# First attention of a two-layer adaLN network: the value product is moved behind the sum over tokens

### What does this kernel compute?

```python
h = _layernorm(x, axis=-1) * (1 + ca) + sa
x = x + ga * _L0_attn_ref(h, ...)

qkv = (x @ Wqkv).reshape(Bb, Nn, 3, H, D).transpose(2, 0, 3, 1, 4)     # H = 16 heads of D = 16
q, k, v = (qkv[0], qkv[1], qkv[2])
gates = jax.nn.sigmoid(x @ Wg + bg)
q = jax.nn.elu(q * gates) + 1.0
k = jax.nn.elu(k * gates) + 1.0
kv = jnp.einsum('bhnd,bhne->bhde', k, v)
qkv_out = jnp.einsum('bhnd,bhde->bhne', q, kv)
k_sum = k.sum(axis=2)
normalizer = jnp.einsum('bhnd,bhd->bhn', q, k_sum)[..., None]
out = qkv_out / (normalizer + 1e-08)
return out.transpose(0, 2, 1, 3).reshape(Bb, Nn, Cc) @ Wp + bp
```

### Which lines change?

- Values are no longer made for each tile. The keys are multiplied with the normalised rows `xn` (before modulation) and summed over all tokens of the batch in bank 7; after the last group the sum is scaled (`kxT`) and multiplied once with the value weights.
- What the shift `sa` contributes is a rank-one term: the shift times the value weights (`shift_kv`, four products in the first half) times the sum of the keys, which VectorE accumulates while it writes `kT`.
- The transposes of the previous half's keys stand directly behind the gate product, ahead of q and k.
- VectorE normalises the next group's rows at the beginning of the second half, ahead of the gated products. The statistics stay where they were.
- ScalarE's copies of v are gone; a few VectorE operations at the end of the batch are new.

```diff
...
         kT = sb("kT", [P, 2, GN], on=l0)
         qT = sb("qT", [P, K, N], on=l0)
         k_tok = sb("k_tok", [P, 2, GT, P], on=l0)
-        v_tok = sb("v_tok", [P, 2, GT, K, P + 2], on=l0)
+        kxT = sb("kxT", [P, K, C], on=l0)
+        shift_wide = sb("shift_wide", [P, K, P], on=l0)
+        shift_kv = sb("shift_kv", [P, K, P], on=l0)
+        k_parts, k_sum = sb("k_parts", [P, K, GB], on=l0), sb("k_sum", [P, K], on=l0)
         head_mask = sb("head_mask", [P, P], on=l0)
         head_of = sb("head_of", [P, HC], on=l0)
         kv_ext = sb("kv_ext", [P, K, P + HC], on=l0)
...
+        KV_STEPS = 9
...
                         nc.scalar.activation(th[:], bank[4][:], ACT.Tanh, scale=0.5, bias=gate_bias[:, c:c + 1]).then_inc(th_made, 1)
                         if c or i:
                             turned_k(g - 1 + c, 1 - c)
-                        act.wait_ge(v_ready, K * g + c + 1)
-                        nc.scalar.activation(v_tok[:, u, 2 * c:2 * c + 2, :, 0:P], bank[5][:].rearrange("p (a k c) -> p a k c", a=2, k=K), ACT.Copy).then_inc(v_made, 1)
                         act.wait_ge(min_made, K * g + c + 1)
                         nc.scalar.activation(mqk[:], mqk[:], ACT.Exp).then_inc(exp_made, 1)
                         if b == 0 and c == 0 and i in ROWS_AT:
...
                     if i < GB - 1:
                         modulate(b, 0, 0, 2 * GB * b + i + 1, 1 - u)
                 turned_k(GB * (b + 1) - 1, 1)
+                act.wait_ge(kv_added, b + 1)
+                for k in range(K):
+                    nc.scalar.activation(kxT[:, k], bank[7][:, k * C:(k + 1) * C], ACT.Copy, scale=mod_col[:, 0, 1, k, b:b + 1]).then_inc(kx_made, 1)
                 if b == 0:
                     act.wait_ge(mod_step, 4)
                 for s in range(SLOTS):
...
                     dve.wait_ge(w_loaded, 48)
                     nc.vector.tensor_scalar(gate_bias[:], gate_bias[:], 0.5, None, ALU.mult).then_inc(w_scaled, 1)
                     nc.vector.tensor_scalar(wqkv[:, :, 0:2 * C], wqkv[:, :, 0:2 * C], 0.5, None, ALU.mult).then_inc(w_scaled, 1)
+                nc.vector.tensor_copy(shift_wide[:], mod_col[:, 0, 0, :, b:b + 1].to_broadcast([P, K, P])).then_inc(kvx_made, 1)
                 for i in range(GB):
                     g, u = GB * b + i, i % 2
                     for c in range(K):
...
                         elif b:
                             take_digit(0, h - 1, bank[0][:, 0:3])
                             next_round(0, h - 1)
+                        if c and i < GB - 1:
+                            dve.wait_ge(gate_ready, K * g + c + 1)
+                            ln_apply(tiles_of(g + 1), [xn[:, 1 - u, j] for j in range(GT)], n + i + 1)
                         dve.wait_ge(th_made, K * g + c + 1)
                         dve.wait_ge(qk_ready, K * g + c + 1)
                         for a in range(2):
...
                             if b == 0 and i < 2:
                                 dve.wait_ge(x_loaded[i + 1], 16)
                             ln_stats(tiles_of(g + 1), n + i + 1)
-                        elif i < GB - 1:
-                            ln_apply(tiles_of(g + 1), [xn[:, 1 - u, j] for j in range(GT)], n + i + 1)
                         if b == 0 and i == GB - 1 and c == 1:
                             copy_columns(0, 2, 4, 1, bank[0])
                         if b:
                             next_round(0, h)
                         dve.wait_ge(exp_made, K * g + c + 1)
 
-                        nc.vector.scalar_tensor_tensor(kT[:, c], uqk[:, 1], 0.0, mqk[:, 1], ALU.max, ALU.add).then_inc(qkp_made, 1)
+                        nc.vector.scalar_tensor_tensor(kT[:, c], uqk[:, 1], 0.0, mqk[:, 1], ALU.max, ALU.add, accum_out=k_parts[:, c, i:i + 1]).then_inc(qkp_made, 1)
                         nc.vector.scalar_tensor_tensor(qT[:, c, i * GN:(i + 1) * GN], uqk[:, 0], 0.0, mqk[:, 0], ALU.max, ALU.add).then_inc(qkp_made, 1)
                         dve.wait_ge(qkp_made, 2 * (K * g + c + 1))
+                        if (i, c) == (0, 1):
+                            dve.wait_ge(kx_ready, 2 * b + 1)
+                            nc.vector.tensor_tensor(shift_kv[:], bank[5][:, 0:K * P].rearrange("p (k c) -> p k c", k=K),
+                                                    head_mask[:].rearrange("p (o c) -> p o c", o=1).to_broadcast([P, K, P]), ALU.mult).then_inc(kvx_made, 1)
                         if b == 0 and (i, c) == (GB - 2, 1):
                             finish_rows(0, mag[:])
                         if b == 0 and (i, c) == (GB - 1, 0):
...
                         if b and c == 0:
                             add_output_bias(g)
                 n += GB
-                dve.wait_ge(kv_added, b + 1)
+                mask = head_mask[:].rearrange("p (o c) -> p o c", o=1).to_broadcast([P, K, P])
+                from_bank = bank[5][:, 0:K * P].rearrange("p (k c) -> p k c", k=K)
+                nc.vector.tensor_reduce(k_sum[:], k_parts[:], AX.X, ALU.add).then_inc(kvx_made, 1)
+                dve.wait_ge(kvx_made, KV_STEPS * b + 3)
                 for c in range(K):
-                    kv = bank[7][:, c * (P + 2):(c + 1) * (P + 2)]
-                    nc.vector.tensor_tensor(kv_ext[:, c, 0:P], kv[:, 0:P], head_mask[:], ALU.mult).then_inc(kvx_made, 1)
-                    nc.vector.tensor_scalar(kv_ext[:, c, P:P + HC], head_of[:], kv[:, P:P + 1], None, ALU.mult).then_inc(kvx_made, 1)
+                    nc.vector.tensor_scalar(kv_ext[:, c, P:P + HC], head_of[:], k_sum[:, c:c + 1], None, ALU.mult).then_inc(kvx_made, 1)
+                    nc.vector.tensor_scalar(shift_kv[:, c], shift_kv[:, c], k_sum[:, c:c + 1], None, ALU.mult).then_inc(kvx_made, 1)
+                dve.wait_ge(kx_ready, 2 * (b + 1))
+                nc.vector.tensor_tensor(kv_ext[:, :, 0:P], from_bank, mask, ALU.mult).then_inc(kvx_made, 1)
+                dve.wait_ge(kvx_made, KV_STEPS * b + 8)
+                nc.vector.tensor_tensor(kv_ext[:, :, 0:P], kv_ext[:, :, 0:P], shift_kv[:], ALU.add).then_inc(kvx_made, 1)
                 dve.wait_ge(bias_added, GB * (b + 1))
                 for s in range(SLOTS):
                     if s < TB:
...
                     turn(n, 0)
                     pe.wait_ge(mod_step, 2)
                     pe.wait_ge(w_loaded, 48)
-                nc.tensor.matmul(bank[7][:, 0:K * (P + 2)], zeros[0:1, :], wg[0:1].rearrange("p k c -> p (k c)")[:, 0:K * (P + 2)], start=True, stop=True, skip_group_check=True)
+                nc.tensor.matmul(bank[7][:], zeros[0:1, :], wg[0:1].rearrange("p k c -> p (k c)"), start=True, stop=True, skip_group_check=True)
                 if b:
                     turn(n, 0)
 
...
                         last = nc.tensor.transpose(bank[6][:, j * P:(j + 1) * P], kT[:, c, j * P:(j + 1) * P], ident[:])
                     last.then_inc(kt_ready, 1)
 
-                def add_kv(g, c, u, end):
+                def add_kx(g, c, u, end):
                     pe.wait_ge(kt_made, K * g + c + 1)
-                    pe.wait_ge(v_made, K * (g + 1))
-                    for j in range(GT):
-                        last = nc.tensor.matmul(bank[7][:, c * (P + 2):(c + 1) * (P + 2)], k_tok[:, c, j], v_tok[:, u, j, c],
-                                                start=False, stop=j == GT - 1, skip_group_check=True)
+                    for k in range(K):
+                        for j in range(GT):
+                            last = nc.tensor.matmul(bank[7][:, k * C + c * P:k * C + (c + 1) * P], xn[:, u, j, k * P:(k + 1) * P], k_tok[:, c, j],
+                                                    start=False, stop=j == GT - 1, skip_group_check=True)
                     if end:
                         last.then_inc(kv_added, 1)
 
...
                                 last = nc.tensor.matmul(bank[to][:], w, hT[:, u, k], start=k == 0, stop=k == K - 1)
                             if what != 1:
                                 last.then_inc(gate_ready if what == 0 else qk_ready, 1)
+                            if what == 0 and (c or i):
+                                turn_k(g - 1 + c, 1 - c)
                             if b and what != 1:
                                 p = 2 * (K * i + c) + what // 2
                                 if p == 0:
...
                                 else:
                                     sum_counts(0, p - 1, bank[0][:, 0:3])
 
-                        if c or i:
-                            turn_k(g - 1 + c, 1 - c)
-                        wait(pe, v_made, K * g + c)
-                        for j in (2 * c, 2 * c + 1):
-                            for k in range(K):
-                                last = nc.tensor.matmul(bank[5][:, (j % 2) * C:(j % 2 + 1) * C], hT[:, u, k, j * P:(j + 1) * P],
-                                                        wqkv[:, k, 2 * C:3 * C], start=k == 0, stop=k == K - 1)
-                        last.then_inc(v_ready, 1)
+                        if c + i == 0:
```

(31 more changed lines are left out.)

### What does the profiler show before the change?

The page is one execution under the profiler, slowest core; times in us unless marked ns, Lnnn a source line. Parts: engine busy times, 40 slices in busy tenths (PEclk is TensorE's granted clock), DMA queues, the critical chain, the costliest instruction groups (busy, mean ns, idle before and its releaser), DMA issues.

```text
span 1393.4 us, 23976 instructions
## 1 busy us (share of the span) xinstructions
PE 1280.0 (92%) x7884; PEld 1064.6 (76%) x7885; DVE 840.6 (60%) x2524; ACT 597.0 (43%) x1366; POOL 401.5 (29%) x322
## 2 busy tenths in 40 slices
PE   7989889878999999999998999999973599999996
PEld 4557545668999999999995566666662599999995
DVE  5467387876787767666654277777668433333332
ACT  3332223236777977877862333222210323322231
POOL 1000000012665655655543011111001133333332
PEclk9999799988999999999999999999986799999998
DMA  7001300024544544543644100000005666555650
GB/s 253 0 0 61 124 1 1 31 88 129 134 119 115 134 118 117 137 130 99 178 106 145 53 16 31 31 31 30 31 16 179 233 186 186 172 172 180 186 156 7
DMA packets 84211, 143.42 MB, mean 103 GB/s; under 512 B 13648, under 2 KB 69568, under 8 KB 77984
## 3 DMA queue, kind: packets, MB, share of 16 engines
q1 hardware_dynamic: 63328, 115.95, 23.9%
q0 software_dynamic: 20800, 26.44, 10.7%
HBM read 112.79 MB, written 30.49 MB: 103 GB/s over the span
## 4 chain that ended last, share of the span: by engine, by line
PE 70%; issue 23%; DVE 3%; ACT 2%; POOL 1%; DMA 1%; POOLq 0%; DVEq 0%; SPq 0%; ACTq 0%
PE bank L1938 13%; PE bank L1885 13%; PE bank L2133 10%; PE bank L2156 10%; PE bank L1994 6%; PE bank L2088 2%; PE bank L2003 2%; PE bank L2010 2%; PE bank L2092 2%; PE bank L1998 2%; PE bank L1868 1%; PE bank L1876 1%; PE bank L2054 1%; PE bank L2094 1%; PE bank L2064 1%
## 5 line engine op out<-in xcount | busy, mean ns | idle before, releaser
L592 POOL TENSOR_TENSOR rstd<-var_eps,half 128x4 f32<-128x4 f32 x48 | 57.2, 1191 | 564.1 <-DVE var_eps L1017 564.1
L655 POOL DMA_INDIRECT acc_dram<-y_out,put_tok x80 | 141.0, 1762 | 165.4 <-DVE y_out L1321 153.5
L1364 DVE TENSOR_TENSOR hid_lo<-hid,hid_hi 128x258 fp32r<-128x258 f32 (+1 forms) x256 | 109.3, 427 | 129.2 <-ACT hid L843 127.2
L925 ACT ACTIVATE o_midT<-bank,o_b 128x128 f32<-128x128 f32 x312 | 85.2, 382 | 203.0 <-DVE o_b L1616 189.4
L839 ACT ACTIVATE hid_hi<-bank,b_now 128x258 fp32r<-128x258 f32 (+1 forms) x256 | 123.5, 482 | 90.2 <-PE bank L1938 87.0
L1938 PE MATMUL bank<-pT_hi,w_hi 128*128 128x256 f32 (+1 forms) x512 | 150.7, 294 | 4.0 <-DVE pT_lo L1293 2.4
L1885 PE MATMUL bank<-hid_hi,w_hi 128*128 128x256 f32 (+1 forms) x512 | 147.3, 288 | 0.0
L2133 PE MATMUL bank<-oT,w_now 128*128 128x128 f32 x1248 | 147.0, 277 | 0.0
L1938 PE MATMUL bank<-pT_hi,w_lo 128*128 128x256 f32 (+1 forms) x512 | 146.0, 285 | 0.0
L1938 PE MATMUL bank<-pT_lo,w_hi 128*128 128x256 f32 (+1 forms) x512 | 145.6, 284 | 0.0
L1885 PE MATMUL bank<-hid_lo,w_hi 128*128 128x256 f32 (+1 forms) x512 | 144.7, 283 | 0.0
(11 more groups left out here) (288 smaller groups left out, 2529.1 us busy)
## 6 DMA issues: line engine op xcount, KB each, us to landing
w_now<-ew_in SPq DMA_DIRECT2D x39, 1024.0 KB, 6.4
w_raw<-L_ffn_w_in SPq DMA_DIRECT2D x32, 1024.0 KB, 5.1
e_w<-ew_in SPq DMA_DIRECT2D x8, 1024.0 KB, 10.3
feat_dram<-feat_n SPq DMA_DIRECT2D x8, 514.0 KB, 3.3
norm_dram<-xn SPq DMA_DIRECT2D x8, 512.0 KB, 3.0
acc_dram<-X SPq DMA_DIRECT2D x8, 512.0 KB, 4.1
y_dram<-X SPq DMA_DIRECT2D x8, 512.0 KB, 3.0
X<-L_attn_x_in SPq DMA_DIRECT2D x1, 2048.0 KB, 17.6
```

What stands on the lines that cost most here:

```text
L655: nc.gpsimd.indirect_dma_start(out=acc_dram, out_offset=rows_at(put_tok, q, j), in_=y_out[0:n, q % 2, j], in_offset=None, bounds_check=B * ...
L925: nc.scalar.activation(o_midT[:, u, m], bank[1 + m // 2][:, (m % 2) * P:(m % 2 + 1) * P], ACT.Relu, bias=o_b1[:, u, m:m + 1]).then_inc(o_m ...
L1364: nc.vector.tensor_tensor(hid_lo[:, m, 0:n], hid[:, m % 4, 0:n], hid_hi[:, m, 0:n].bitcast(f32), ALU.subtract).then_inc(hid_lo_made, 1)
```

### How long did it take before?

| | before |
| --- | --- |
| median of 3 runs | 1396.44 us (1394.33 to 1396.63) |
| profiled execution, its own time | 1395.16 us |
| span of its profile | 1393.4 us |
| TensorE, VectorE, ScalarE, GpSimd busy | 1280.0, 840.6, 597.0, 401.5 us |
| granted TensorE clock, mean | 0.954 |

### Did it help?

| | before | after |
| --- | --- | --- |
| median | 1395.88 us (4 runs, 1394.33 to 1396.63) | 1412.55 us (4 runs, 1404.96 to 1417.16) |
| profiled execution, its own time | 1395.16 us | 1404.96 us |
| span of its profile | 1393.4 us | 1403.2 us |

The account below looks back on a forecast made before the run. The prediction took TensorE to bound batch 0 and VectorE to be as tight in batch 1. Batch 0 -5, batch 1 groups +6 and -1, tails +6 gave +6 us, shaded to +5: 1401.5 us, range 1391 to 1409.

Parts of the forecast that it names:

- a gain of 5 us before its tail: Batch 0, limited by TensorE: seven v products and two row waits leave, smaller additions come; about 5 us gained.
- Each half loses 0.75 us of TensorE work: Token-group loops: v product of 1.89 us removed per half, key sum about 1.0 us longer; about 0.75 us less.
- Batch 1: a group goes from 20.9 to 22.9 us: Batch 1 loop: normalisation delays VectorE's gated product 1.4 us, second half adds 0.6; three groups +6, last gains about 1.
- The wait of the row transposes for the digit: Batch 1, second half: row transposes still wait for a search digit, with no v product or key transpose to fill it.
- Tails: about 3 us more each: End of each batch: key sum 1.0 us longer, then two copies, four products, two VectorE operations; twice 3 is +6.
- The sum: Whole kernel: -5 + 6 - 1 + 6 = +6 us, shaded to +5, 1401.5 us.
- The other side: VectorE absorbs the normalisation, 1392 us: Batch 1: TensorE limits there too, also gaining 5 us before its tail; about 1392 us; faster by over 0.2% had 0.27.

### Why was the prediction right in direction and wrong in size?

The forecast was 1401.5 us, 1391 to 1409, slower by 5; the median is 1412.55, slower by 16.7. The direction was right and the size was not, and batch 0, forecast as a gain of 5 us before its tail, gave 1.3 us in the better of two profiled executions of the changed kernel (1404.96 us) and lost 2.5 us in the other (1415.99 us).

**The main cause of the outcome.** The v product, 1.89 us, that each second half of a group lost had been standing in time in which TensorE would have waited for VectorE and ScalarE. With the new sum alone TensorE waits 2.18 us for the normalised rows just where the product stood; in the changed kernel it waits 2.0 to 3.7 us for the modulated rows, the keys or the digit. And stretches at the half clock followed some of these waits. With useless products put into most of them, the changed kernel took 1402.42 us instead of 1414.92, beside 1394.92 us for the kernel before: 12.5 of the 20.0 us of loss in that comparison came back so. In the profiled executions a group of batch 1 behind the first took 21.96 us with these products in place, as long as an undisturbed one without them, against 23.19 us for one with a half-clock stretch, so what came back is what the half clock had cost. The whole loss lies ahead of the expert stages: what follows their first rounding of weights takes 1094.1 us in both profiles of the changed kernel and 1094.7 before. The Trainium skill, TensorE: Matmul & The Clock Gate, Part 1: The HAM clock gate, section "What's actually happening", says that the half rate is the default and that activity releases it; by that rule filler products would help, and the trace agrees, 23.8 us at the half clock with them against 37.6 and 64.8 us without (27.3 us in the kernel before). The same section says that the number of slow products varies between runs of one kernel. The trace agrees with this too: one wait of 1.97 us was followed by a gate product of 2.69 us in one execution and of 1.99 us in another.

Point by point:

- *Each half loses 0.75 us of TensorE work.* Right as a count: in the better profile TensorE's busy time fell by 10.3 us. In the other it rose by 1.5 us, as products at the half clock take longer. The step built on it, about 5 us gained in batch 0 before its tail, failed. Measured, the last gate product started 1.3 us earlier (87.28 us, against 88.60) in the better profile, and 2.5 us later (91.10) in the other. A group went from 22.43 to 21.30 us in the better one: the first halves gained 0.8 us, but the gate product behind each second half now waits 1.97 us for the modulated rows, which ScalarE makes only behind the exponential, where it waited 0.2 us before, and the prediction had not seen that wait. The products that zero the bank for the new sum grew from 1.23 to 2.07 us, twice, and were not counted.
- *Batch 1: a group goes from 20.9 to 22.9 us.* The place was right and the mechanism in part. The size was 21.96 us in an undisturbed group, half of the increase, and 23.19 us in one with a half-clock stretch: the first half became 0.9 us shorter, the second 1.9 us longer. The longest wait of that second half, 2.85 us for the keys ahead of q and k, was not in the forecast for this batch. Of the 1.38 us of normalisation ahead of the gated product only some 0.5 us stand in the way, as q and k end at 211.95 us and the normalisation at 212.49. The wait of the row transposes for the digit came as forecast, 2.3 to 2.7 us. With the two moves alone (key transposes ahead of q and k, normalisation ahead of the gated product) and the v products kept, the kernel before took 1400.93 us instead of 1394.92; with the new sum and without the moves it took 1407.03.
- *Tails: about 3 us more each.* In batch 0 2.5 us (13.59 us from the last gate product to the first product with the key sum, then 16.06). In batch 1 5.55 us (13.45, then 19.00), of which 1.5 us is the key sum running at the half clock, 3.51 us instead of 2.03, and 2.1 us a longer wait for the last keys, 2.51 us instead of 0.45. With the moves undone and the waits filled, the kernel with the new sum has tails 2.0 and 2.6 us longer than before.
- *The sum.* It failed in two places. Its first term, -5 us in batch 0, was a gain from work that was in good part cover: -1.3 and +2.5 us measured. And it assumed, without saying so, that all of it runs at the full clock: each wait was priced at its length, as if TensorE idle for 2 us cost 2 us. The two executions of the changed kernel differ by 11.0 us with the same waits, by 27.2 us more at the half clock.
- *The other side: VectorE absorbs the normalisation, 1392 us.* It did so for some 0.8 of the 1.38 us of normalisation, as above, but TensorE stood waiting for the keys and for the digit meanwhile, so batch 1 gained nothing.

With most waits filled, 7.5 us of the loss are left (1402.42 against 1394.92). The profiled execution of that kernel reaches the expert stages 7.8 us later than the kernel before, and its timeline divides them: 2.5 us in the loop of batch 0, where the two half-clock stretches that are left cost 1.7 us each, 2.5 and 4.1 us in the tails, 0.8 us between the batches, as much as the larger zero product, -0.3 us in the loop of batch 1, and -1.9 us behind the second tail. That is one execution of each kernel. With the two moves undone as well, the filled kernel took 1400.88 us, 1.5 us less, timed at another time and within the scatter of both, so what the moves cost once the clock is kept up is not resolved. It is not shown either that products put into the last unfilled waits of batch 0 would bring their 3.4 us.

### What carries over to other kernels?

Before taking work off the busiest engine, ask what that work hides. If the engine waits for another right behind it, the saving can be zero, and the idle time may cost more than its length, by a lower TensorE clock in what follows. Here the first halves of a group became 0.8 to 0.9 us shorter, which the second halves of batch 1, 1.9 us longer, gave back twice over. In a loop in which two engines take turns, read the dependency that closes the loop from the timeline of one period and count the waits that the change will open. Where the executions of a kernel scatter more after a change than before, profile a second one and compare the granted clock at the same waits.

### What did the runs show of the hardware?

Waits of TensorE of about 2 us were enough to be followed by the half clock, though not each time, and the length of the wait alone did not decide it. Behind three waits of 1.97 us the clock fell not once in one execution of the changed kernel and twice in another. In single executions it fell behind one wait of 2.84 us and not behind one of 2.85, behind one of 2.00 us and not behind the next of 2.00, and, with the new sum alone, behind one of 1.68 us and not behind another of 1.68. Two profiles of one kernel, with the same waits to 0.4 us in total for each of the three main ones, had 37.6 and 64.8 us at the half clock and differed by 11.0 us in span. One such stretch cost 1.3 to 1.7 us in these loops: q and k took 4.94 us and, in another kernel, 5.38 us instead of 3.68, a key sum 3.51 instead of 2.03.
